# Switch attention: the border's output split one step later, and first-head maxima between projections

**Profiler page.** The page is one execution under the profiler, slowest core; times in us unless marked ns, Lnnn a source line. Parts: engine busy times, 40 slices in busy tenths (PEclk is TensorE's granted clock), DMA queues, the critical chain, the costliest instruction groups (busy, mean ns, idle before and its releaser), DMA issues. The chain is left out here.

```text
span 4218.2 us, 84221 instructions
## 1 busy us (share of the span) xinstructions
PE 3788.9 (90%) x33931; PEld 2487.4 (59%) x33931; DVE 3436.4 (81%) x4806; ACT 3200.8 (76%) x5294; POOL 69.3 (2%) x47
## 2 busy tenths in 40 slices
PE   5689999999999979999999976799999999999776
PEld 2346666666666746666666662366666666666655
DVE  6559999999999758888888836599999999998465
ACT  5578988988888558887777846688888988887322
POOL 0000000000000000000000000000000000000011
PEclk8799999999999989999999998999999999999888
DMA  4853323232232100000000018733323233231200
GB/s 134 246 124 48 46 38 52 38 48 43 41 48 35 18 21 1 1 2 1 1 1 1 1 37 238 193 37 48 43 40 49 39 46 42 40 50 18 57 1 11
DMA packets 555716, 208.52 MB, mean 49 GB/s; under 512 B 470832, under 2 KB 528304, under 8 KB 553280
## 3 DMA queue, kind: packets, MB, share of 16 engines
q1 hardware_dynamic: 555328, 203.13, 26.9%
HBM read 114.72 MB, written 88.08 MB: 48 GB/s over the span
## 5 line engine op out<-in xcount | busy, mean ns | idle before, releaser
L1019 DVE TENSOR_TENSOR prob<-prob 128x1024 f16<-128x1024 f32 x1024 | 1348.2, 1365 | 148.6 <-ACT prob L916 144.2
L910 ACT ACTIVATE fold<-psum 128x512 f16<-128x512 f32 x2048 | 1194.1, 613 | 187.1 <-PE psum L777 176.4
L808 PE MATMUL psum<-vpack,prob 128*128 128x129 f16 x8192 | 1139.5, 221 | 49.1 <-DVE prob L1019 42.6
L810 PE MATMUL psum<-vpack,prob 128*128 128x129 f16 x8192 | 1135.4, 220 | 0.0
L916 ACT ACTIVATE prob<-psum 128x1024 f32<-128x1024 f32 x1024 | 1049.4, 1030 | 27.3 <-PE psum L791 27.3
L808 PEld LDWEIGHTS psum<-vpack,prob 128*128 128x128 bf16 x8192 | 798.2, 98 | 237.9 <-DVE prob L1019 118.2
L810 PEld LDWEIGHTS psum<-vpack,prob 128*128 128x128 f16 x8192 | 803.3, 98 | 205.8 <-issue 2.1
L777 PE MATMUL psum<-qkv 128*128 128x512 f16 x2048 | 780.9, 384 | 78.5 <-ACT fold L910 42.5
L790 PE MATMUL psum<-qkv 128*128 128x512 f16 x2048 | 777.6, 380 | 5.3 <-ACT prob L916 3.0
L791 PE MATMUL psum<-qkv 65*128 65x512 f16 x2048 | 782.2, 382 | 0.0
L1005 DVE TENSOR_TENSOR fold<-fold 128x2048 f16<-128x2048 f16 (+2 forms) x768 | 599.1, 780 | 119.8 <-ACT fold L910 102.3
(11 more groups left out here) (220 smaller groups left out, 4323.4 us busy)
## 6 DMA issues: line engine op xcount, KB each, us to landing
qkv<-qk_dram SPq DMA_DIRECT2D x108, 256.0 KB, 4.8
qkv<-qk_dram SPq DMA_DIRECT2D x336, 64.0 KB, 4.2
pv_dram<-arena SPq DMA_DIRECT2D x32, 512.0 KB, 5.0
qk_dram<-prob SPq DMA_DIRECT2D x32, 512.0 KB, 6.8
v_dram<-arena SPq DMA_DIRECT2D x16, 1024.0 KB, 5.1
vpack<-v_dram SPq DMA_DIRECT2D x256, 64.0 KB, 4.1
o_dram<-o_now SPq DMA_DIRECT2D x128, 128.0 KB, 2.5
arena<-o_dram SPq DMA_DIRECT2D x128, 128.0 KB
```

Source lines behind the costliest of these rows:

```text
L808: pe.matmul(o_ps[:, b, 0:2 * D + 1], p_hi(i)[:, cols], v, start=kt == 0 and b % 2 == 0, stop=False, skip_group_check=True)
L810: mm = pe.matmul(o_ps[:, b, 0:2 * D + 1], p_lo(i)[:, cols], v, start=False, stop=kt == NT - 1, skip_group_check=True)
L910: act.activation(fold[:, gr % 2, i % 2, kc * QC:(kc + 1) * QC], banks0[p % 3] if first(n) else work[p % 2], ACT.Copy, scale=1.0 / MAX_UNIT ...
L1019: dve.tensor_tensor(p_lo(i), prob[:, i % PB, :], p_hi(i), ALU.subtract).then_inc(sem["lo_done"], 1)
```

**Starting point.**

| what | value |
|---|---|
| median of 3 runs | 4219.97 us (4214.68 to 4223.48) |
| the profiled execution, its time | 4219.96 us |
| its span | 4218.2 us |
| TensorE busy | 3788.9 us (90%) |
| VectorE busy | 3436.4 us (81%) |
| ScalarE busy | 3200.8 us (76%) |
| TensorE busy from 640 to 712 us, within one head | 69.13 of 72.00 us |
| the next two normalised border blocks, ScalarE L929 | starts at 719.62 and 794.41 us |

**Reference program.**

```python
def _L0_ffn_ref(x, Wq, Wk, Wv, Ws, Wd, Wo):
    q = einsum('btc,hdc->bhtd', x, Wq); k = einsum('btc,hdc->bhtd', x, Wk)
    w, sel = top_k(einsum('btc,hec->bthe', x, Ws), 2)            # 8 experts, 2 taken
    mix_v = einsum('bthk,bthke->bthe', sigmoid(w), one_hot(sel))
    v = einsum('bthe,bted->bhtd', mix_v, einsum('btc,edc->bted', x, Wv))
    probs = softmax(einsum('bhid,bhjd->bhij', q * DH ** -0.5, k))
    attn = einsum('bhij,bhjd->bihd', probs, v)
    mask_o = one_hot(top_k(einsum('btc,hec->bthe', x, Wd), 2)[1]).sum(axis=3)
    return einsum('bthe,bthd,efd->bthf', mask_o, attn, Wo).sum(axis=2)
x = x + 0.5 * _L0_ffn_ref(layernorm(x), ...)
x = x + causal_attention(layernorm(x))
x = x + 0.5 * _L0_ffn_ref(layernorm(x), ...)
# then two hyper-network FFNs with a window attention between them
```

**Modification.** At a head's border, `output_hi` of the last block moves from step 2 to step 3 on ScalarE, and `output_lo` from step 4 to step 5 on VectorE. In the front part, the groups of head 0's maxima move forward on TensorE and ScalarE, each in front of a pair of projections or between two; VectorE's order there is the same. The load of head 0's q and k (`load_qk(0)`) moves forward in the transfer queue, from behind the stores of the last experts' values to behind `store_qk(2)`. Nothing is added or removed.

```diff
@@ moves (the transfer queue)
                 store_qk(1)
                 store_qk(2)
+                for s in range(2):
+                    sp.wait_ge(sem[f"qk_stored{s}"], past[f"qk_stored{s}"] + 32)
+                load_qk(0)
                 store_mix(1)
                 store_experts(4)
                 store_experts(5)
...
                 store_experts(6)
                 store_experts(7)
-                for s in range(2):
-                    sp.wait_ge(sem[f"qk_stored{s}"], past[f"qk_stored{s}"] + 32)
-                load_qk(0)
                 store_qk(3)
@@ head0 of TensorE (ScalarE alike, with copies_of and projections_hi)
                         gates_pe(pe, 3)
+                        maxima_of(0)
                         projections(3)
+                        maxima_of(1)
                         projections(4)
-                        maxima_of(0)
-                        maxima_of(1)
                         mix_pe(pe, 2)
                         mix_pe(pe, 3)
+                        maxima_of(2)
                         projections(5)
-                        maxima_of(2)
                         maxima_of(3)
                         mix_pe(pe, 4)
                         mix_pe(pe, 5)
+                        maxima_of(4)
                         projections(6)
-                        maxima_of(4)
                         mix_pe(pe, 6)
+                        maxima_of(5)
                         projections(7)
-                        maxima_of(5)
                         mix_pe(pe, 7)
                         maxima_of(6)
                         maxima_of(7)
@@ body of ScalarE
-                            if i == 2 and not first(n):
+                            if i == 3 and not first(n):
                                 output_hi(n - 1, NCH - 1)
@@ body of VectorE
-                            if i == 4 and not first(n):
+                            if i == 5 and not first(n):
                                 output_lo(n - 1, NCH - 1)
```

More of the change, by code:

```diff
@@ L946, in head0 @@
                         gates_act(act, 3)
+                        copies_of(0)
                         projections_hi(3)
+                        copies_of(1)
                         projections_hi(4)
-                        copies_of(0)
-                        copies_of(1)
                         mix_act(act, 2)
                         mix_act(act, 3)
+                        copies_of(2)
                         projections_hi(5)
-                        copies_of(2)
                         copies_of(3)
@@ L957, in head0 @@
                         mix_act(act, 5)
+                        copies_of(4)
                         projections_hi(6)
-                        copies_of(4)
                         mix_act(act, 6)
+                        copies_of(5)
                         projections_hi(7)
-                        copies_of(5)
                         mix_act(act, 7)
```

**Forecast.** TensorE was taken to set the pace inside heads, with ScalarE running dry at borders. Borders 39 us plus front 24 us make 63 us; 4220 - 63 = 4157 us, between 4125 and 4192 us in 8 cases of 10.

**After the run.** Faster: a run takes 1.5% less time than it did.

The kernel after the change took 4153.66 us (median of 4 runs, 4150.58 to 4161.71) against 4217.33 us before in the same comparison: 63.7 us less, a ratio of 0.9851 with a 95% interval of 0.9831 to 0.9871. The forecast was 4157 us.

A forecast was written before the change was run, and what follows sets the result against it.

The forecast's parts named there:

- The border, 30 x 1.3 = 39 us: At the 30 head borders of the two layers, filling ScalarE's idle time before L929 was to save 39 us.
- I take 1.3 of the 1.8 us per border: TensorE's border waits were 1.4 us for ScalarE's copies and 0.4 us for a low part; 1.3 us was to go.
- VectorE's late low parts: At a border, TensorE's wait for a low part from VectorE, 0.4 us, was expected to remain.
- The front, 12 us per layer, 24 us: In each layer's front part, 12 us of a possible 16 us was to show, 24 us for two layers.
- Hidden folding: Before the expert mixing, projections were to hide VectorE's folding of maxima at three of four places, about 4 us each, 12 us.
- 4 us net: In the front, the 12.6 us wait for q and k falls, but experts' stores are pushed back; 4 us kept.
- The cut for the busy queue: In the front, the busy transfer queue was to keep part of the gain from showing: 12 of 16 us per layer.
- The strongest way to the other side: Early load delays experts' stores and mixing loads 12.6 us; fronts lose 25 us each, about 4270 us; any slowdown given 0.04.

**Why the prediction was right in the sum, and where its terms were not.**

The main cause of the measured gain is the border between heads. Before the change ScalarE stood still for about 3.4 us at each of 30 borders, in front of the cast of the last block's output, because VectorE normalises that block only behind a group of maxima and a low part. TensorE, which sets the pace, then ran out of free banks for the next head's maxima and waited 1.4 us for ScalarE's copies. With the cast one step later that wait fell from 113.2 us to 14.6 us in the program, a border from 19.24 to 17.68 us, and with the border changed alone the kernel took 4170.3 us against 4219.6 us, 49.3 us of the 63.7 us. With ScalarE's cast moved alone, and VectorE's low part left, it took 4163.1 us against 4221.4 us, so the cast is the whole of it.

The total was forecast as 63 us and measured as 63.7 us. That it came out so close is in part luck: its two terms were off in opposite directions, the border about 10 us too small and the front about 10 us too large.

- **The border, 30 x 1.3 = 39 us; measured 49 us.** The mechanism was right: the next exponential and three copies, not two, fill ScalarE's idle time, and TensorE's 1.4 us wait for copies is gone. The step that was mis-sized is "I take 1.3 of the 1.8 us per border". VectorE's late low parts do remain, at 0.4 us as before, but an ordinary border still gave 1.56 us: what is left is a step pattern in which TensorE is the limit. Inside a head eight steps take 18.5 us (55.6 us for 24). The two first steps of a head carry no maxima, four matmuls at 0.22 us, which leaves 17.7 us, the length measured.
- **What the forecast did not have: the clock.** At 4 of the 30 borders of before, the granted clock fell at the end of TensorE's 1.4 us gap (within 0.4 us of it), from 1.00 to 0.50 for some 3 us, and each of these cost 1.6 us more. No border of after shows it. The 10 us that the term lacked are 4 x 1.6 = 6.5 us of clock and 28 x 0.26 = 7.3 us of size per border, less 0.8 us at the two borders in front of the last heads (0.9 instead of 1.3 us each) and less 3 us that went back inside the heads. There the low part, now a step later on VectorE, makes the rest of the head about 0.1 us longer.
- **The front, 12 us per layer, 24 us; measured 10.4 and 8.4 us in the trace of the change, and 14.5 us in time with the front changed alone.** The single steps were close. Hidden folding was put at 12 us; ScalarE's four waits in front of the mixing were 4.1, 4.9, 3.9 and 4.1 us and one of 6.6 us is left, so 10.4 us. The load of head 0's q and k, moved forward in the transfer queue, was put at 4 us net: with the load moved alone a front was 6.3 and 8.6 us shorter. By the last mixing each front had in fact gained 19 us, more than the 16 us of the forecast. The cut for the busy queue, 4 us per layer, is the step that was too small: the tail, from the last mixing copy to the first copy-out of head 0, grew from 35 and 36 us to 44 and 46 us. The last projections now end right before the last mixing, so when v's last store is ready the queue is still issuing their stores: it begins 4.6 and 5.6 us after the last mixing copy instead of 0.8 us. Then the row loads and those stores, 2 MB, stand in front of it: the values could be loaded 12.0 and 11.0 us after its start instead of 5.3 and 7.4 us. Together that is 10.6 and 8.5 us, what the tail grew by within 2 us. With the 2 MB left out this second wait was 8.7 and 8.6 us and the tail 3.3 us shorter in each layer; the start of the store stayed late. TensorE's clock was low for 20.5 us in the first of these tails, but behind the arrival of the values the way to the first output took 20.6 us against 21.7 us before, so the clock is not the cause there; in the second it was low for 17.1 us against 6.9 us and the way took 22.5 us against 20.9 us, so it can be at most 1.6 us of the 10 us. How the rest of the second wait divides between the row loads and other transfers was not tested.
- **The strongest way to the other side**, that the early load of q and k delays the experts' stores so far that each mixing waits, for about 4270 us, did not come about. The gates did wait longer for the stores (12.2 us instead of 6.2 us on ScalarE), but the 12.6 us wait for q and k vanished against it. The other half of the front's change could have lost by itself: with the order changed and the load left at its late place TensorE waited 31.2 us for q and k and the kernel was 29.1 us slower than before. The order and the place of the load had to move together.

Within the intervals the two halves of the change add up: 49.3 us and 14.5 us alone, 63.7 us together.

**What to carry to other kernels.**

When an engine that runs in program order waits for a result that another engine makes late, ask what stands behind that wait: here one cast held three copies that TensorE needed, and moving it a single step was worth 1.2% of the kernel. Move the part that waits, not its whole chain: the cast had to move, and its partner on VectorE was better left. And when the front of a pipeline is packed more tightly, follow its transfers to the end of it, since half of what the front had gained here was given back, to a last store that was issued later and landed later.

**What the runs showed of the hardware that was not expected.**

A short wait of TensorE can take the clock with it. At one border between heads, from 938.17 to 959.02 us of before and 20.85 us long, TensorE waited 0.4 us and, 1.3 us after that, 1.4 us. Three windows of 2 us show the longer gap and what followed. Columns: window, length, busy time and instructions of TensorE, its weight loads, VectorE, ScalarE and GpSimd, then granted clock, DMA share and GB/s.

```profile
944.00:946.00 2.00, 0.59 (x10) 0.42 (x8) 1.89 (x2) 1.99 (x4) 0.00 (x0) 0.95 0.12 11
946.00:948.00 2.00, 2.00 (x6) 0.62 (x6) 0.71 (x1) 1.79 (x4) 0.00 (x0) 0.50 1.02 49
948.00:950.00 2.00, 2.00 (x20) 1.61 (x19) 1.36 (x1) 0.86 (x3) 0.00 (x0) 0.70 1.39 122
```

A clock of 0.50 is 1.2 GHz, half of 2.4 GHz. It came at 4 of 28 such borders before, at 4 with the front changed alone (and at both borders in front of the last heads, where the gaps are 0.6 and 1.1 us), at 4 with the early load alone and at 2 with the order alone: 14 of 112, always at the end of the same gap. In the four traces in which that gap is gone, none of 120 borders showed it. So the gap makes a fall possible, not certain, and a short wait of TensorE has a price above its own length: here 1.6 us in one case of eight. What picks the one is not settled.

The starts of 512-column matmuls on TensorE's timeline show the two levels behind the first front part of the kernel after: 0.22 us apart from 237.73 to 237.95 us, 0.43 us apart from 238.62 to 239.05 us. The Trainium skill, page "TensorE: Matmul & The Clock Gate", section "Wait — 56ns, not 53.3ns?", gives 426.7 ns from start to start at 512 columns for the lower level and 215.7 ns for the higher one, and the trace agrees.

The queue showed the other thing: a store of 1 MB, ready at 230.09 us, began at 233.99 us, because the queue was still issuing four stores of 512 KB, and landed 11.9 us later. In before it found the queue free, began at once and landed after 5.2 us. The Trainium skill, page "DMA: Bandwidth & Descriptors", section "Queues, rings and completion order", says that "On each SDMA engine descriptors are consumed in ring order"; that the store landed 3.3 us sooner when nearly 2 MB in front of it on the same queue were left out agrees with it.
